# A ring of seven weight sets for the second expert layer, and its results fetched, added and stored tile by tile

## The chip, the cores and the metric

The kernel runs on one core of one Trainium2 chip. The metric is the device time of the whole program in microseconds (us), from the first instruction to the last, weights and inputs read from HBM and the result written back to it. One launch computes the whole reference.

## The reference, cut to what matters

The program is two layers of a graph network on 625 nodes with 256 features. Each layer is a graph convolution plus an attention mixer on the normalised nodes, added to the nodes, and then a layer of experts, added too. The change touches the last of these stages, the experts of the second layer: 64 experts, 256 to 512 to 256 features, two experts for each node.

```python
xf = x.reshape(-1, D)                      # 625 x 256, already normalised
logits = xf @ Wr + br                      # 625 x 64
topk_logits, topk_idx = jax.lax.top_k(logits, 2)
gates = jax.nn.softmax(topk_logits, axis=1)
combine = zeros((T, E)).at[arange(T)[:, None], topk_idx].add(gates)
out = zeros((T, 256))
for e in range(64):
    h = jax.nn.relu(xf @ W1[e] + b1[e])    # W1[e] is 256 x 512
    y = h @ W2[e] + b2[e]                  # W2[e] is 512 x 256
    out = out + combine[:, e:e + 1] * y
# the caller: x = x + experts(layernorm(x)), and x is the result of the program
```

## The kernel before

The kernel is written by engine: each engine has its own program, and semaphores tie them together. The order on an engine, and on the DMA queue that it issues to, is the order of its program. SP issues loads and stores on a queue of its own, ACT issues stores on another, POOL issues gathers (rows picked by an index) and plain loads on a third. Node tensors are cut in five tiles of 125 rows (`TP`, `NT`), so `x` is 125 partitions by 5 by 256.

The second expert layer works on pairs of experts, 32 of them, `s` from 0 to 31. Each expert has room for 64 nodes (`CAP`), so a pair is a block of 128 rows. First the normalised nodes are written to HBM (`xn_rows[1]`, L615, by SP), and the router finds for each of the 128 rows of each pair which node it is (`spots`, L2030). Then, for each pair:

- POOL gathers the 128 rows from HBM into one of four buffers (`gather_rows`, L658, `xe_loaded`).
- TensorE turns them (`turn_rows`, L1359), DVE copies them out of PSUM.
- TensorE multiplies by the first weights (`hidden`, L1370, eight matmuls), ACT copies the result (L1595), TensorE turns it (`turn_hidden`, L1379), DVE adds the bias and cuts at zero.
- TensorE multiplies by the second weights (`result`, L1393, sixteen matmuls), ACT copies the result and stores 128 rows to HBM (`ys`, L1603).

In step `s` of the TensorE loop stand `turn_hidden(s - 1)`, `turn_rows(s + 1)`, `hidden(s)`, `result(s - 1)`, in this order.

The weights of a pair are a set of two transfers of 1 MB: `ew[..][0]` for the first layer (w1 below), `ew[..][1]` for the second (w2). A ring of five sets lies in `arena` (`EW_AT`, `RING`). Sets 0 and 1 are loaded early. Sets 2 to 4 are loaded when the second graph convolution has finished with the arena (`c_out` at 14, L611 to L613), and the router runs after that. From pair 5 on, a buffer is loaded again when it has been used: SP loads w1 of pair `s` after `hidden(s - 5)` (L617, L618), POOL loads w2 of pair `s` after `result(s - 5)` (L738, L739), behind the gather of pair `s` in POOL's program.

The end of the kernel: when the last `ys` store has landed, POOL fetches for each node its two result rows, ten gathers of 125 rows (`fetch(ys)`, L665), five for the first expert of the nodes (`ya`) and then five for the second (`yb`). DVE adds five tiles when all of `ya` is there and five more when all of `yb` is there (`add_results`, L2154), then tests on a flag whether an expert had more than 64 nodes (it takes a slow way then; here it doesn't), and releases SP (L2461), which stores all five tiles of `x` in one transfer (L626) and waits for it.

Of the kernel before, what the change touches and what calls it, by code (L numbers as in the profile page):

```python
# [98 lines left out]
def gps_kernel(nc, a):  # L99
    with ExitStack() as ctx:  # L100
        def sb(name, shape, dt=F32):
            return ctx.enter_context(nc.sbuf_tensor(name, shape, dt))

        def sem(name):
# [31 lines left out]
        bcomb = sb("bcomb", [128, NH * NK])  # L136
        early = sb("early", [128, NT * 3 * DB // 2])
        b1rows = early[0:E1, 0:H1]
# [12 lines left out]
        wb = shared[:, 4096:8192].rearrange("p (s n) -> p s n", s=2)  # L151
        lwo = sb("lwo", [128, 2, KD, D])
        loopw = lwo[:, 0]
        wq = sb("wq", [128, KD, D])
        wkv = sb("wkv", [128, KD, 2 * D])
        wo = lwo[:, 1]
# [9 lines left out]
        xnT = sb("xnT", [128, KD, NP])  # L166
        xT2 = sb("xT2", [128, KD, NP])
        ya = sb("ya", [TP, NT, D])
# [7 lines left out]
        big = sb("big", [128, 8, NP])  # L176
        qphi = sb("qphi", [128, KD, NP])
        kphi_all = sb("kphi", [128, NT, D])
        kphi = kphi_all[0:TP]
# [11 lines left out]
                         for k in range(3))  # L191
# [98 lines left out]
        ew = [[arena[:, at:at + 2048].rearrange("p (e n) -> p e n", e=2) for at in pair] for pair in EW_AT]  # L290
        RING = len(EW_AT)

# [24 lines left out]
        ld_lists, ld_comp, ld_qkv, ld_wo = sem("ld_lists"), sem("ld_comp"), sem("ld_qkv"), sem("ld_wo")  # L317
        types_ready, types_mm, types_out = sem("types_ready"), sem("types_mm"), sem("types_out")
        coef_mm, coef_out, comp_ready, unit_mask = (sem("coef_mm"), sem("coef_out"), sem("comp_ready"),
                                                    sem("unit_mask"))  # L320
        row_ready, row_mm = sem("row_ready"), sem("row_mm")
        coef_wide, p_added = sem("coef_wide"), sem("p_added")
# [40 lines left out]
        xe_loaded = [sem(f"xe_loaded{i}") for i in range(4)]  # L363
        ew1_loaded = [sem(f"ew1_loaded{i}") for i in range(RING)]
        ew2_loaded = [sem(f"ew2_loaded{i}") for i in range(RING)]
        ew2_more = [sem(f"ew2_more{i}") for i in range(RING)]
# [3 lines left out]
        s_y, s_y_out = sem("s_y"), sem("s_y_out")  # L370
        y_got, sparse_done = [sem("y_got0"), sem("y_got1")], sem("sparse_done")
        o_ready, o_stored = sem("o_ready"), sem("o_stored")

# [83 lines left out]
        def _(sp):  # L457
# [153 lines left out]
            for s in range(2, RING):  # L611
                sp.dma_start(ew[s][0], w1v[s]).then_inc(ew1_loaded[s], 16)
                sp.dma_start(ew[s][1], w2v[s]).then_inc(ew2_loaded[s], 16)  # L613
            sp.wait_ge(norm_ready, 6)
            sp.dma_start(node_major(xn_rows[1].ap()), xn[:, :, :]).then_inc(xn_stored, 16)  # L615
            for s in range(RING, E1 // 2):
                sp.wait_ge(s_h, s - RING + 1)  # L617
                sp.dma_start(ew[s % RING][0], w1v[s]).then_inc(ew1_loaded[s % RING], 16)  # L618
            sp.wait_ge(sparse_done, 1)
            crowded = sp.value_load(overi[0:1, 0:1], min_val=0, max_val=1)  # L620
            with sp.If(crowded > 0):
                dense_weights(sp, 0, a["L1_ffn_W1"], a["L1_ffn_W2"], E1)
            with sp.Else():
                sp.nop()
            sp.wait_ge(o_ready, NT)
            sp.dma_start(node_major(a["out"]), x[:, :, :]).then_inc(o_stored, 16)  # L626
            sp.wait_ge(o_stored, 16)


        @block.gpsimd  # L630
        def _(pool):
# [108 lines left out]
            for q in range(3):  # L740
                pool.wait_ge(y_stored[q], 16 * ((E1 // 2 + 2 - q) // 3))
            fetch(ys)


        @block.tensor
        def _(pe):
# [30 lines left out]
            turned()  # L777
            pe.wait_ge(types_ready, 1)
            for u in range(NCU):
# [6 lines left out]
            pe.matmul(ps[0:EP, 3, 0:EG], ones[0:1, 0:EP], glow, start=True, stop=True).then_inc(ed_mm, 1)  # L786
            pe.wait_ge(comp_ready, 1)
            pe.wait_ge(types_out, 3)
# [27 lines left out]
            def list_rows():  # L816
                pe.wait_ge(row_ready, 1)
                pe.wait_ge(coef_out, 6)
                for h, n in ((0, 128), (1, 32)):
                    m = pe.transpose(ps[:, 6, h * 128:h * 128 + n], row128[0:n, h, :], ident[0:n, 0:n])  # L820
                m.then_inc(row_mm, 1)
# [541 lines left out]
            def hidden(s):  # L1363
                pe.wait_ge(ew1_loaded[s % RING], 16 * (s // RING + 1))
                pe.wait_ge(s_xT_out, s + 1)
                if s >= 2:
                    pe.wait_ge(s_h_out, s - 1)
                for k in range(KD):
                    for e in range(2):
                        m = pe.matmul(ps[64 * e:64 * e + 64, 2 + s % 2, :], xeT[:, s % 2, k, 64 * e:64 * e + 64],  # L1370
                                      ew[s % RING][0][:, e, k * H1:(k + 1) * H1], start=(k == 0), stop=(k == KD - 1))
                m.then_inc(s_h, 1)
# [10 lines left out]
            def result(s):  # L1383
                if s < RING:
                    pe.wait_ge(ew2_loaded[s], 16)
                else:
                    pe.wait_ge(ew2_more[s % RING], 16 * (s // RING))
                pe.wait_ge(s_hT_out, s + 1)
                if s >= 2:
                    pe.wait_ge(s_y_out, s - 1)  # L1390
                for k in range(4):
                    for e in range(2):
                        m = pe.matmul(ps[64 * e:64 * e + 64, 6 + s % 2, 0:D], hact[:, s % 2, k, 64 * e:64 * e + 64],  # L1393
                                      ew[s % RING][1][:, e, k * D:(k + 1) * D], start=(k == 0), stop=(k == 3))
                m.then_inc(s_y, 1)
# [13 lines left out]
            expert_bias(E1, b2e1)  # L1409
            pe.wait_ge(sparse_done, 1)  # L1410
            crowded = pe.value_load(overi[0:1, 0:1], min_val=0, max_val=1)
# [7 lines left out]
        def _(act):  # L1419
# [168 lines left out]
            sqrt_of(gmean[:, :], gmean[:, :], 9)  # L1588
            sqrt_of(rstd[:, :], rstd[:, :], 10)
            gates()  # L1590
            def keep_hidden(s):
# [13 lines left out]
            for s in range(E1 // 2 + 1):  # L1605
                if s < E1 // 2:
                    keep_hidden(s)
                if s:
                    keep_result(s - 1)
            act.wait_ge(sparse_done, 1)  # L1610
            crowded = act.value_load(overi[0:1, 0:1], min_val=0, max_val=1)
# [7 lines left out]
        def _(dve):  # L1619
# [72 lines left out]
            for h, n in enumerate(ROWCH):  # L1692
# [20 lines left out]
            tt(compblk[:, :, :], compk[:, :].unsqueeze(1).to_broadcast([CU * R0, CU, KC]),  # L1713
               sameunit[:, :].unsqueeze(2).to_broadcast([CU * R0, CU, KC]), ALU.mult).then_inc(comp_ready, 1)

            dve.wait_ge(ed_mm, 1)
            tt(types[:, :, :], ps[0:EP, 1, 0:EC].unsqueeze(2).to_broadcast([EP, EC, R0]),
               iota_f[0:EP, 0:R0].unsqueeze(1).to_broadcast([EP, EC, R0]), ALU.is_equal).then_inc(types_ready, 1)
            v.tensor_reduce(glow, ps[0:1, 2, 0:EC].rearrange("p (g u) -> p g u", u=GC), AX.X, ALU.min
# [21 lines left out]
            def edge_lists():  # L1741
                dve.wait_ge(ld_lists, 96)
                mark(v.tensor_copy(src16[:, :], srcpm))
                mark(v.tensor_copy(row128[:, 0, :], raw128[:, 0, :]))
                v.tensor_copy(row128[0:32, 1, :], raw128[0:32, 1, :]).then_inc(row_ready, 1)
                done(v.memset(dcmp[:, :], 0.0))
                mark(tt(dcmp[0:EP, 0:EC - 1], dpm[:, 0:EC - 1], dnx[:, 0:EC - 1], ALU.not_equal))
                done(tt(dcmp[0:EP - 1, EC - 1:EC], dpm[0:EP - 1, EC - 1:EC], dnx[0:EP - 1, EC - 1:EC], ALU.not_equal))
                v.tensor_scalar(aflag[:, :], dcmp[:, :], -BIG, None, ALU.mult).then_inc(lists_ready, 2)
                dve.wait_ge(lists_ready, 2)  # L1750
                done(v.memset(dcmp[:, :], 0.0))
                mark(tt(dcmp[0:EP, 0:EC - 1], dpm[:, 0:EC - 1], dnx[:, 0:EC - 1], ALU.is_gt))
                done(tt(dcmp[0:EP - 1, EC - 1:EC], dpm[0:EP - 1, EC - 1:EC], dnx[0:EP - 1, EC - 1:EC], ALU.is_gt))
                v.tensor_reduce(unsorted[:, :], dcmp[:, :], AX.X, ALU.add).then_inc(wide_out, 1)
# [393 lines left out]

            def add_results(n):

                for k in range(2):
                    dve.wait_ge(y_got[k], 80 * (n + 1))
                    for t in range(NT):
# [36 lines left out]

            done(add_results(0))

# [260 lines left out]
            expert_bias(E1)  # L2453
            add_results(1).then_inc(sparse_done, 1)
            dve.wait_ge(sparse_done, 1)
            crowded = dve.value_load(overi[0:1, 0:1], min_val=0, max_val=1)
# [35 lines left out]
```

## Time and profile before

| | us |
|---|---|
| three runs | 1009.72, 1010.34, 1012.81 |
| median | 1010.34 |
| the profiled execution | 1008.6 |
| its span, first to last instruction | 1006.6 |
| mean granted TensorE clock in it | 0.859 of full speed |

Busy in the span: TensorE 719.1 us (71%), DVE 481.3 (48%), POOL 197.0 (20%), ACT 161.2 (16%). The second expert layer takes about the last fifth of the span: its first gather is issued at 791.88 and its last `ys` store at 975.44, and the span ends at 1006.6. Times in the rows further down are microseconds from the start of the span.

### The profile page before, as it was taken

What the parts mean: (1) busy time and instruction counts of PE and PEld (TensorE: products, weight loads), DVE (VectorE), ACT (ScalarE), POOL (GpSimd) and SP (SyncE); (2) the same over time, 40 slices, a digit from 0 to 9 for tenths busy, and PEclk for the clock granted to TensorE, in tenths of its full rate; (3) what the DMA queues carried; (4) which work ended last, traced back from release to release, by engine and by line L of the source; (5) the groups of instructions that cost most, each with busy time, mean ns of one, the idle gap of its engine ahead of it and who ended that gap; (6) DMA issues with size and microseconds to landing.
All of it is one profiled execution on the core that took longest, in us unless ns stands there. A gap on an engine that the chain in (4) does not pass through costs nothing.

```text
span 1006.6 us, 13483 instructions
## 1 busy us (share of the span) xinstructions
PE 719.1 (71%) x4944; PEld 532.5 (53%) x4944; DVE 481.3 (48%) x1144; ACT 161.2 (16%) x355; POOL 197.0 (20%) x211
## 2 busy tenths in 40 slices
PE   2468757979979549999736988877034597888980
PEld 1355646868868448998634555534023354444440
DVE  7437888665562531111442457598465422222231
ACT  0301211124111003322000121111000021111110
POOL 3000000000000012221505445470200233323213
PEclk9988877999989659999567999889655599999995
DMA  3430100000000057996811445564160299999932
GB/s 110 96 125 1 49 1 2 1 2 1 2 1 3 25 183 264 326 326 212 236 41 51 127 122 149 142 172 123 37 251 25 73 348 411 410 411 409 410 122 74
DMA packets 84499, 147.74 MB, mean 147 GB/s; under 512 B 10961, under 2 KB 57641, under 8 KB 84428
## 3 DMA queue, kind: packets, MB, share of 16 engines
q1 hardware_dynamic: 58438, 84.97, 24.9%
q0 software_dynamic: 18336, 55.09, 16.3%
q10 hardware_dynamic: 7654, 6.75, 2.0%
q8 instruction: 43, 0.70, 0.3%
q14 instruction: 28, 0.23, 0.1%
HBM read 127.45 MB, written 19.31 MB: 146 GB/s over the span
## 4 chain that ended last, share of the span: by engine, by line
PE 49%; DVE 21%; DMA 13%; issue 4%; POOL 3%; DVEq 1%; ACT 1%; POOLq 0%; SPq 0%; ACTq 0%
DMA big<-xn_rows,spots 11%; PE ps L1259 6%; PE ps L1115 5%; PE ps L1129 5%; PE ps L920 5%; DVE arena L1628 3%; PE ps L807 3%; PE ps L1370 3%; PE ps L966 3%; PE ps L1393 2%; DVE arena L2357 2%; DVE ya L1628 2%; PE ps L931 2%; PE ps L906 2%; DVE big L1904 2%
## 5 line engine op out<-in xcount | busy, mean ns | idle before, releaser
L658 POOL DMA_INDIRECT big<-xn_rows,spots x46 | 45.1, 981 | 451.2 <-DVE spots L2030 429.4
L966 PE MATMUL ps<-big 125*128 125x144 bf16 x825 | 94.2, 241 | 20.0 <-DVE big L1628 11.6
L1628 DVE TENSOR_TENSOR arena<-arena,ps 125x400 f32 x110 | 57.8, 525 | 89.4 <-PE ps L968 79.2
L966 PEld LDWEIGHTS ps<-big 125*128 125x128 bf16 x825 | 84.2, 107 | 25.8 <-DVE big L1628 14.4
L1259 PE MATMUL ps<-arena,early 125*128 125x512 bf16 (+1 forms) x315 | 77.0, 401 | 21.7 <-DVE arena L2357 16.3
L968 PE MATMUL ps<-big 125*128 125x64 bf16 x825 | 92.1, 204 | 0.0
L968 PEld LDWEIGHTS ps<-big 125*128 125x128 bf16 x825 | 81.7, 104 | 6.4 <-issue 4.2
L1628 DVE TENSOR_TENSOR big<-ps,b1cols 128x512 f32<-128x512 f32 x32 | 22.1, 691 | 118.0 <-PE ps L1379 118.0
L2357 DVE TENSOR_TENSOR_SCAN arena<-arena,ps 128x512 f32<-128x512 bf16 (+1 forms) x41 | 51.5, 1257 | 47.2 <-PE ps L1275 35.9
L1370 PE MATMUL ps<-arena,big 128*64 128x512 f32 x256 | 66.7, 645 | 0.0
L1259 PEld LDWEIGHTS ps<-arena,early 125*128 125x128 bf16 x315 | 31.0, 104 | 62.5 <-DVE arena L2357 19.6
L1393 PE MATMUL ps<-arena,big 128*64 128x256 f32 x512 | 60.7, 379 | 1.3 <-issue 1.3
L1904 DVE TENSOR_SCALAR big<-iota,srcf 125x640 bf16<-125x640 f16 x165 | 57.7, 379 | 0.0
L920 PE MATMUL ps<-arena,xn 125*128 125x250 f32 (+1 forms) x240 | 50.9, 361 | 8.0 <-ACT tmpf L1464 6.7
L1115 PE MATMUL ps<-big,arena 128*128 128x128 f32 x448 | 54.1, 280 | 2.3 <-DVE big L2118 2.3
L1115 PEld LDWEIGHTS ps<-big,arena 128*128 128x128 f32 x448 | 53.7, 197 | 3.5 <-issue 2.9
L1393 PEld LDWEIGHTS ps<-arena,big 128*64 128x64 f32 x512 | 37.0, 137 | 33.8 <-issue 20.1
L717 POOL DMA_INDIRECT lwo<-btab,srcs x40 | 39.6, 991 | 67.3 <-issue 48.2
L1473 ACT COPY picks<-big 125x624 bf16<-125x624 bf16 x55 | 37.9, 707 | 83.9 <-DVE big L1628 83.5
L1129 PE MATMUL ps<-arena,big 128*128 128x256 f32 x224 | 50.5, 379 | 0.0
L920 PEld LDWEIGHTS ps<-arena,xn 125*128 125x128 f32 x240 | 41.2, 199 | 14.0 <-ACT tmpf L1464 8.1
L717 POOL DMA_INDIRECT kphi<-btab,srcs x40 | 41.2, 1031 | 34.2 <-PE ps L1265 23.5
(353 smaller groups left out, 1119.7 us busy)
## 6 DMA issues: line engine op xcount, KB each, us to landing
arena<-in_L_ffn_W_dram SPq DMA_DIRECT2D x53, 1024.0 KB, 9.6
arena<-in_L_ffn_W_dram POOLq DMA_DIRECT2D x39, 1024.0 KB, 13.5
rtab<-arena SPq DMA_DIRECT2D x40, 256.0 KB, 3.7
arena<-new_node SPq DMA_DIRECT2D x40, 128.0 KB, 3.3
ys<-big ACTq DMA_DIRECT2D x32, 128.0 KB, 7.1
arena<-src_list SPq DMA_DIRECT2D x20, 125.0 KB
arena<-in_L_mix_W_dram SPq DMA_DIRECT2D x2, 1024.0 KB, 7.2
fys<-big ACTq DMA_DIRECT2D x14, 128.0 KB, 3.6
```

Of the source, the lines that this page charges most:

```text
L717: pool.indirect_dma_start(fetched[i % 2][:, 4 * h + j, :], None, btab.ap(), bass.IndirectOffsetOnAxis(ap=srcs[:, c:c + 1].bitcast(U32), ax ...
L920: m = pe.matmul(ps[:, 6, 0:(t1 - t0) * TP], xn[:, s, c * 128:(c + 1) * 128], adj5[:, b, s, t0 * TP:t1 * TP], start=(s == 0), stop=(s == NT ...
L966: pe.matmul(psflat[:, at:at + K2 * WIN], ohs[:, s, u, t * TP:t * TP + 128], pieces[:, 0:K2 * WIN], start=first and t % 2 == 0, stop=False, ...
L968: m = pe.matmul(psflat[:, at + K1 * WIN:at + K2 * WIN], ohs[:, s, u, t * TP:t * TP + 128], pieces[:, K2 * WIN:KC * WIN], start=False, stop ...
L1115: m = pe.matmul(ps[:, 2 + 2 * (c % 2) + h, m_ * 128:(m_ + 1) * 128], fw1[:, c % 2, k, (4 * h + m_) * 128:(4 * h + m_ + 1) * 128], fxT[:, c ...
L1129: m = pe.matmul(ps[:, 6 + c % 2, 0:D], fh[:, c % 2, k, :], fw2[:, c % 2, k, :], start=(k == 0), stop=(k == 7))
L1259: m = pe.matmul(ps[:, 6 + b % 2, 0:n], split[:, t, k, :], onehot[:, i % 2, t, h * MB:h * MB + n], start=(k == 0 and t == 0), stop=(k == 2 ...
L1370: m = pe.matmul(ps[64 * e:64 * e + 64, 2 + s % 2, :], xeT[:, s % 2, k, 64 * e:64 * e + 64], ew[s % RING][0][:, e, k * H1:(k + 1) * H1], st ...
L1393: m = pe.matmul(ps[64 * e:64 * e + 64, 6 + s % 2, 0:D], hact[:, s % 2, k, 64 * e:64 * e + 64], ew[s % RING][1][:, e, k * D:(k + 1) * D], s ...
L1628: return v.tensor_tensor(out, p, q, op)
L1904: return v.tensor_scalar(ohs[:, s, u, :], iota16[0:EP, :], col, None, ALU.is_equal)
L2357: v.tensor_tensor_scan(runs[:, b % 2, 0:n], arep[:, b % 4, 0:n], ps[:, 6 + b % 2, 0:n], runs[:, (b - 1) % 2, MB - 1:MB] if b else -3e38, A ...
```

## The change

The ring gets seven sets. The two more lie in buffers that earlier stages have finished with: w1 of set 5 in the first eight rows of the bias and norm rows (`rows`), w2 of set 5 in the weights of the mixers (`mixw`, which now holds what were `lwo`, `wq` and `wkv`), w1 of set 6 in `turned2` (what were `xT2` and `qphi`), w2 of set 6 in `kept2` (what were `kphi` and `early`). Since `kphi` is used until the router has placed the nodes, SP waits for `spots_out` before it loads w2 of set 6; the other three new transfers are issued with those of sets 2 to 4. The store of the normalised nodes moves from SP to ACT. The gathers of the end are issued tile by tile, both experts of a tile behind one another; DVE adds a tile when its two gathers have landed, and SP stores each tile by itself. SP reads the flag of full experts before the end, and the final wait for `o_ready` is left to the slow way. Some semaphores are merged (`types_ready`, `comp_ready` and `row_ready` become counts of `edges_ready`; the new sets use semaphores of earlier loads with an offset).

```diff
-        early = sb("early", [128, NT * 3 * DB // 2])
+        kept2 = sb("kept2", [128, NT * D + NT * 3 * DB // 2])
+        early = kept2[:, NT * D:NT * D + NT * 3 * DB // 2]
...
-        lwo = sb("lwo", [128, 2, KD, D])
+        mixw = sb("mixw", [128, 5 * KD * D])
+        lwo = mixw[:, 0:2 * KD * D].rearrange("p (a c d) -> p a c d", a=2, c=KD)
         loopw = lwo[:, 0]
-        wq = sb("wq", [128, KD, D])
-        wkv = sb("wkv", [128, KD, 2 * D])
+        wq = mixw[:, 2 * KD * D:3 * KD * D].rearrange("p (c d) -> p c d", c=KD)
+        wkv = mixw[:, 3 * KD * D:5 * KD * D].rearrange("p (c d) -> p c d", c=KD)
...
-        xT2 = sb("xT2", [128, KD, NP])
+        turned2 = sb("turned2", [128, 2 * KD * NP])
+        xT2 = turned2[:, 0:KD * NP].rearrange("p (c n) -> p c n", c=KD)
...
-        RING = len(EW_AT)
+        ew.append([rows[:, 0:8, :].rearrange("p (e a) d -> p e (a d)", e=2),
+                   mixw[:, 0:2048].rearrange("p (e n) -> p e n", e=2)])
+        ew.append([turned2[:, 0:2048].rearrange("p (e n) -> p e n", e=2),
+                   kept2[:, 0:2048].rearrange("p (e n) -> p e n", e=2)])
+        RING = len(ew)
...
+        y_tile = ((y_got[0], 80), (y_got[1], 80), (xe_loaded[0], 8 * E1 // 4), (xe_loaded[1], 8 * E1 // 4),
+                  (xe_loaded[2], 8 * E1 // 4))
...
             for s in range(2, RING):
                 sp.dma_start(ew[s][0], w1v[s]).then_inc(ew1_loaded[s], 16)
-                sp.dma_start(ew[s][1], w2v[s]).then_inc(ew2_loaded[s], 16)
-            sp.wait_ge(norm_ready, 6)
-            sp.dma_start(node_major(xn_rows[1].ap()), xn[:, :, :]).then_inc(xn_stored, 16)
+                if s < RING - 1:
+                    sp.dma_start(ew[s][1], w2v[s]).then_inc(ew2_loaded[s], 16)
+            sp.wait_ge(xn_stored, 32)
+            sp.wait_ge(spots_out, 2)
+            sp.dma_start(ew[RING - 1][1], w2v[RING - 1]).then_inc(ew2_loaded[RING - 1], 16)
             for s in range(RING, E1 // 2):
                 sp.wait_ge(s_h, s - RING + 1)
                 sp.dma_start(ew[s % RING][0], w1v[s]).then_inc(ew1_loaded[s % RING], 16)
-            sp.wait_ge(sparse_done, 1)
             crowded = sp.value_load(overi[0:1, 0:1], min_val=0, max_val=1)
             with sp.If(crowded > 0):
+                sp.wait_ge(sparse_done, NT)
                 dense_weights(sp, 0, a["L1_ffn_W1"], a["L1_ffn_W2"], E1)
+                sp.wait_ge(o_ready, NT)
+                sp.dma_start(node_major(a["out"]), x[:, :, :]).then_inc(o_stored, 16)
+                sp.wait_ge(o_stored, 16)
             with sp.Else():
-                sp.nop()
-            sp.wait_ge(o_ready, NT)
-            sp.dma_start(node_major(a["out"]), x[:, :, :]).then_inc(o_stored, 16)
-            sp.wait_ge(o_stored, 16)
+                for t in range(NT):
+                    sp.wait_ge(sparse_done, t + 1)
+                    sp.dma_start(a["out"][t * TP:(t + 1) * TP, :], x[:, t, :]).then_inc(o_stored, 16)
+                sp.wait_ge(o_stored, 16 * NT)
...
-            fetch(ys)
+            for t in range(NT):
+                for k in range(2):
+                    pool.indirect_dma_start((ya, yb)[k][:, t, :], None, ys.ap(),
+                                            bass.IndirectOffsetOnAxis(ap=get[:, k, t:t + 1], axis=0)
+                                            ).then_inc(y_tile[t][0], 16)
...
-            pe.wait_ge(types_ready, 1)
+            pe.wait_ge(edges_ready, 3)
...
             sqrt_of(rstd[:, :], rstd[:, :], 10)
+            act.wait_ge(norm_ready, 6)
+            act.dma_start(node_major(xn_rows[1].ap()), xn[:, :, :]).then_inc(xn_stored, 16)
             gates()
...
             expert_bias(E1)
-            add_results(1).then_inc(sparse_done, 1)
-            dve.wait_ge(sparse_done, 1)
+            for t in range(NT):
+                dve.wait_ge(y_tile[t][0], y_tile[t][1] + 32)
+                done(v.scalar_tensor_tensor(out=x[:, t, :], in0=ya[:, t, :], scalar=gate[:, t, 2:3], in1=x[:, t, :],
+                                            op0=ALU.mult, op1=ALU.add))
+                v.scalar_tensor_tensor(out=x[:, t, :], in0=yb[:, t, :], scalar=gate[:, t, 3:4], in1=x[:, t, :],
+                                       op0=ALU.mult, op1=ALU.add).then_inc(sparse_done, 1)
+            dve.wait_ge(sparse_done, NT)
```

## Rows read from the trace of the kernel before

**Rows 1.** Waits between 775 and 1007: who waited for whom, total, times, longest

```profile
PE ps L1359 <- DMA big<-xn_rows,spots: 25.8, 21, 4.3
```

**Rows 2.** Stretches of 5 us: busy time by engine, granted clock, DMA share, GB/s

```profile
750.00:755.00 5.00, 0.00 (x0) 0.00 (x0) 4.90 (x6) 0.00 (x0) 0.00 (x0) 0.50 0.18 70
...
805.00:810.00 5.00, 5.00 (x34) 2.43 (x32) 1.45 (x3) 0.96 (x2) 1.58 (x2) 0.95 0.53 180
...
850.00:855.00 5.00, 4.55 (x30) 2.47 (x30) 0.61 (x2) 0.96 (x2) 0.80 (x2) 1.00 1.03 410
...
960.00:965.00 5.00, 5.00 (x36) 2.63 (x34) 1.45 (x3) 0.96 (x2) 0.00 (x0) 1.00 0.53 202
...
1000.00:1005.00 5.00, 0.00 (x0) 0.00 (x0) 0.00 (x0) 0.00 (x0) 0.00 (x0) 0.50 0.32 110
```

**Rows 3.** DMA issues between 775 and 985: count, size, median us to landing

```profile
arena<-in_L_ffn_W_dram SPq DMA_DIRECT2D x27, 1024.0 KB, 10.5
arena<-in_L_ffn_W_dram POOLq DMA_DIRECT2D x27, 1024.0 KB, 17.6
ys<-big ACTq DMA_DIRECT2D x32, 128.0 KB, 7.1
big<-xn_rows,spots POOLq DMA_INDIRECT x32, 17.3
```

**Rows 4.** Timeline of TensorE in the pair loop, first weights: start, duration

```profile
808.65 1.94 PE L1370 MATMUL ps<-arena,big 128*64 128x512 f32 x8
...
826.70 1.94 PE L1370 MATMUL ps<-arena,big 128*64 128x512 f32 x8
...
832.14 1.94 PE L1370 MATMUL ps<-arena,big 128*64 128x512 f32 x8
...
938.55 3.63 PE L1370 MATMUL ps<-arena,big 128*64 128x512 f32 x8
...
944.75 1.94 PE L1370 MATMUL ps<-arena,big 128*64 128x512 f32 x8
...
967.42 1.94 PE L1370 MATMUL ps<-arena,big 128*64 128x512 f32 x8
```

**Rows 5.** Timeline before and at the start of the pair loop

```profile
733.85 0.38 SPq L612 DMA_DIRECT2D arena<-in_L_ffn_W_dram  x1
...
758.69 0.30 SPq L615 DMA_DIRECT2D xn_rows<-xn  x1
...
795.16 0.70 PE L1359 MATMUL ps<-ident,big 128*128 128x128 f32 x2 [4.28 <-DMA big<-xn_rows,spots]
...
808.12 0.75 POOL L739 DMA_DIRECT2D arena<-in_L_ffn_W_dram  x1 [8.74 <-PE ps L1393]
...
808.32 0.40 PE L1359 MATMUL ps<-ident,big 128*128 128x128 f32 x2
```

**Rows 6.** The end, chain of waits: start, length

```profile
975.44 1.70 DMA ys<-big
```

**Rows 7.** The end, timeline

```profile
978.01 1.24 POOL L665 DMA_INDIRECT ya<-ys,get  x1 [24.01 <-DMA ys<-big]
...
988.52 2.13 DVE L2154 SCALAR_TENSOR_TENSOR x<-ya,gate,x 125x256 f32<-125x256 f32 x5 [7.29 <-DMA ya<-ys,get]
988.61 1.19 POOL L665 DMA_INDIRECT yb<-ys,get  x1 [0.31 <-issue]
...
991.64 1.20 POOL L665 DMA_INDIRECT yb<-ys,get  x1 [0.30 <-issue]
995.93 2.07 DVE L2154 SCALAR_TENSOR_TENSOR x<-yb,gate,x 125x256 f32<-125x256 f32 x5 [5.29 <-DMA yb<-ys,get]
998.93 0.06 DVE L2461 MEMSET scr<- 128x1 f32 x1 [0.92 <-DVE x L2154]
999.29 0.35 SPq L626 DMA_DIRECT2D out_dram<-x  x1
```

**Rows 8.** Waits of SP's queue between 690 and 1007

```profile
SPq L100 <- DMA out_dram<-x: 6.5, 1, 6.5
```

More of the change, by code:

```diff
@@ L176, in gps_kernel @@
         big = sb("big", [128, 8, NP])
-        qphi = sb("qphi", [128, KD, NP])
-        kphi_all = sb("kphi", [128, NT, D])
+        qphi = turned2[:, KD * NP:2 * KD * NP].rearrange("p (c n) -> p c n", c=KD)
+        kphi_all = kept2[:, 0:NT * D].rearrange("p (t d) -> p t d", t=NT)
         kphi = kphi_all[0:TP]
@@ L317, in gps_kernel @@
         ld_lists, ld_comp, ld_qkv, ld_wo = sem("ld_lists"), sem("ld_comp"), sem("ld_qkv"), sem("ld_wo")
[L318 to L321, printed above, removed]
+        types_mm, types_out = sem("types_mm"), sem("types_out")
+        coef_mm, coef_out, unit_mask = sem("coef_mm"), sem("coef_out"), sem("unit_mask")
+        row_mm = sem("row_mm")
         coef_wide, p_added = sem("coef_wide"), sem("p_added")
@@ L363, in gps_kernel @@
         xe_loaded = [sem(f"xe_loaded{i}") for i in range(4)]
-        ew1_loaded = [sem(f"ew1_loaded{i}") for i in range(RING)]
-        ew2_loaded = [sem(f"ew2_loaded{i}") for i in range(RING)]
+        ew1_loaded = [sem(f"ew1_loaded{i}") for i in range(5)] + [ld_x, ld_basis]
+        ew2_loaded = [sem(f"ew2_loaded{i}") for i in range(5)] + [ld_wo, xn_stored]
+        ew1_before = [0] * 5 + [16, 16]
+        ew2_before = [0] * 5 + [16, 32]
         ew2_more = [sem(f"ew2_more{i}") for i in range(RING)]
@@ L786, in _ @@
             pe.matmul(ps[0:EP, 3, 0:EG], ones[0:1, 0:EP], glow, start=True, stop=True).then_inc(ed_mm, 1)
-            pe.wait_ge(comp_ready, 1)
+            pe.wait_ge(edges_ready, 2)
             pe.wait_ge(types_out, 3)
@@ L816, in list_rows @@
             def list_rows():
-                pe.wait_ge(row_ready, 1)
+                pe.wait_ge(edges_ready, 4)
                 pe.wait_ge(coef_out, 6)
@@ L1363, in hidden @@
             def hidden(s):
-                pe.wait_ge(ew1_loaded[s % RING], 16 * (s // RING + 1))
+                pe.wait_ge(ew1_loaded[s % RING], ew1_before[s % RING] + 16 * (s // RING + 1))
                 pe.wait_ge(s_xT_out, s + 1)
@@ L1384, in result @@
                 if s < RING:
-                    pe.wait_ge(ew2_loaded[s], 16)
+                    pe.wait_ge(ew2_loaded[s], ew2_before[s] + 16)
                 else:
@@ L1409, in _ @@
             expert_bias(E1, b2e1)
-            pe.wait_ge(sparse_done, 1)
+            pe.wait_ge(sparse_done, NT)
             crowded = pe.value_load(overi[0:1, 0:1], min_val=0, max_val=1)
@@ L1609, in _ @@
                     keep_result(s - 1)
-            act.wait_ge(sparse_done, 1)
+            act.wait_ge(sparse_done, NT)
             crowded = act.value_load(overi[0:1, 0:1], min_val=0, max_val=1)
@@ L1713, in _ @@
             tt(compblk[:, :, :], compk[:, :].unsqueeze(1).to_broadcast([CU * R0, CU, KC]),
-               sameunit[:, :].unsqueeze(2).to_broadcast([CU * R0, CU, KC]), ALU.mult).then_inc(comp_ready, 1)
+               sameunit[:, :].unsqueeze(2).to_broadcast([CU * R0, CU, KC]), ALU.mult).then_inc(edges_ready, 1)
             dve.wait_ge(ed_mm, 1)
             tt(types[:, :, :], ps[0:EP, 1, 0:EC].unsqueeze(2).to_broadcast([EP, EC, R0]),
-               iota_f[0:EP, 0:R0].unsqueeze(1).to_broadcast([EP, EC, R0]), ALU.is_equal).then_inc(types_ready, 1)
+               iota_f[0:EP, 0:R0].unsqueeze(1).to_broadcast([EP, EC, R0]), ALU.is_equal).then_inc(edges_ready, 1)
             v.tensor_reduce(glow, ps[0:1, 2, 0:EC].rearrange("p (g u) -> p g u", u=GC), AX.X, ALU.min
@@ L1744, in edge_lists @@
                 mark(v.tensor_copy(row128[:, 0, :], raw128[:, 0, :]))
-                v.tensor_copy(row128[0:32, 1, :], raw128[0:32, 1, :]).then_inc(row_ready, 1)
+                v.tensor_copy(row128[0:32, 1, :], raw128[0:32, 1, :]).then_inc(edges_ready, 1)
                 done(v.memset(dcmp[:, :], 0.0))
@@ L2147, in _, with add_results @@
             rest_of_blocks(dve, lambda: run_blocks(NFULL, NBLK))
-            def add_results(n):
+            def add_results():
                 for k in range(2):
-                    dve.wait_ge(y_got[k], 80 * (n + 1))
+                    dve.wait_ge(y_got[k], 80)
                     for t in range(NT):
@@ L2189, in _ @@
             dve.wait_ge(p_out, 2)
-            done(add_results(0))
+            done(add_results())
             layernorm(xn, x)
```

## The prediction

> **What bounds the kernel now.** I read the page first, by slices: over its last fifth the DMA engines are full for most of the time and TensorE is not, so I went on to the stages that the change touches. The waits of that stretch come next: TensorE stood 25.8 us, in 21 pieces, before `turn_rows`, for gathered rows [rows 1]. The reader is to see that it waits there and not at `hidden` or `result`, so neither w1 nor w2 is what comes last. The stretches tell why the gathers are late: the link runs at 410 GB/s, busy share 1.03, in the middle of the loop [rows 2]. A pair moves two transfers of 1024 KB, a gather and a `ys` store of 128 KB each [rows 3], 2.36 MB, which at 410 GB/s take 5.76 us. The timeline gives the pace of TensorE itself. From 808.65 to 826.70 lie four pairs, 4.51 us each, on weights loaded ahead. From 832.14 to 938.55 lie 18 pairs, 5.91 us each. From 944.75 to 967.42 lie five, 4.53 us each [rows 4]. So the loop is bound by TensorE, then by the link, then by TensorE again, and 18 x 1.40 = 25.2 us are the wait of [rows 1].
>
> Landing times say who gets the link. A w1 lands 10.5 us after its issue, well inside the five pairs that SP has for it. On POOL's queue a w2 takes 17.6 us and a gather 17.3 [rows 3], since the gather of pair s + 1 stands behind w2 of pair s. SP's stream keeps up; POOL's falls behind.
>
> Then the end, by timeline and chain. The last `ys` store lands 1.70 us after its issue [rows 6], the ten gathers follow at about 1.5 us each, the last begins at 991.64, its rows are there at 995.93, five adds take 2.07, the branch on the flag 0.92, and SP stores from 999.29 [rows 7] and waits 6.5 us more [rows 8]. From 995.93 to the end of the span, 1006.6, that is 10.7 us in which nothing else runs.
>
> **The change: the ring.** Two sets more are there when the loop begins. Three of their four transfers go with the load at 733.85, which now ends soon after 750 (share 0.18 from 750 to 755) [rows 5, 2]; 3 x 1.05 MB at 410 GB/s add 7.7 us, to about 759. Nothing is needed of them before the loop, 36 us later; without that cover they would cost their 7.7. The fourth, w2 of set 6, goes out once the nodes are placed, at about 791.
>
> What leaves the loop: four transfers of 2.56 us, 10.2 us of link. Not all of it comes off the time. While TensorE waits, the gathers behind w2 decide, and SP's stream simply runs two pairs further ahead with its two sets: it takes the same share of the link as before. So in the middle only the two w2 count, 2 x 2.56 = 5.1 us. The two w1 come back where SP runs dry: its last load follows `hidden(24)` and not `hidden(26)`. From then on POOL has the link, and the rows show the pace that follows, 4.53 in place of 5.91 [rows 4]: two pairs by 1.4 are 2.8 us. Sum 7.9 us. The floor is far: at 4.51 a pair TensorE could give back all 25 us.
>
> What it costs. In POOL's program the gather of pair 7 comes before w2 of pair 7, and that gather waits for `turn_rows(3)`, done at 808.72. With 0.98 for the gather and 0.3 between, the first w2 goes out at 810.0, not at 808.12 [rows 5], 1.9 us later. The link was half busy then (0.53 from 805 to 810 [rows 2]) and w1 goes on, so I charge 1.9 x 0.53 = 1.0. w2 of set 6 shares the link with the first gathers, for which TensorE waits until 795.16 [rows 5]. If they share evenly, each of the first two gathers, 131 KB, lands 0.3 us later; if they stand behind it, 2.6 us. I take 0.3, as the two are on different queues and the rows show w1 and w2 served side by side. The ring gives 7.9 - 1.3 = 6.6 us. Bounds: all 10.2 at most; 5.1 - 1.9 - 2.6 = 0.6 at least.
>
> **The end.** POOL still issues ten gathers, in another order, so the last rows come at 995.93 again. Four tiles are added and stored by then: a tile takes POOL 3.0 us, DVE about 1.0. After it:
> - two dependent adds instead of five, each about 0.4 to 0.5 by [rows 7]: 1.0 us;
> - from DVE's release to SP's issue 0.3 (998.99 to 999.29), with no test of the flag between, as SP has made it before;
> - the store of one tile. The old one took 0.35 + 6.5 = 6.85 us [rows 7, 8] for 640 KB at 110 GB/s [rows 2], so 5.8 of data and 1.05 beside. A fifth of the data is 1.16, plus 1.05: 2.2 us. The nearest other row, a `ys` store, took 1.70 for 128 rows [rows 6]. Should the tile before still be in the way, it is 1.2 more. I take 2.2, for these are the same 125 rows;
> - 0.5 to the end of the span.
>
> Together 4.0 in place of 10.7: 6.7 us, between 5.5 and 7.2.
>
> The busy share of that last store is 0.32 [rows 2], five engines of sixteen. The Trainium skill, "DMA: Bandwidth & Descriptors", section "Why a DMA increments its semaphore by 16 and not by 1", states that a transfer runs on the largest number of engines up to 16 that divides its outer dimension, which for 125 partitions gives 5. By that the 2.2 stands; by the `ys` row, with 128 partitions on 16 engines, the end would give 7.2.
>
> **Edits that I cost at nothing.** The store of the normalised nodes on ACT: SP issued it at 758.69 [rows 5], ACT stands idle there, and `spots` are not read before 791; behind it on ACT are only the gates, which wait till then. Without that cover: its 0.3 us of issue. SP's new wait for `spots_out` has w2 of set 6 and w1 of pair 7 behind it; the latter waits for `hidden(0)` in any case, which runs after the first turn at 795.16. The merged semaphores count steps that DVE does in the same order. The new buffers are read with the same shapes.
>
> **Rivals.**
> 1. *The ring gives nothing.* SP's stream takes what is freed, and the gathers come as late as before. For it: the gathers and w2 land at 17 us with w1 at 10.5 [rows 3]. Against: the two w2 need not be moved at all. Only the end counts: 1010.3 - 6.7 = 1003.6.
> 2. *All four transfers count.* If SP's stream is slowed along with POOL's in the long first phase, its lead is no cost in the middle. 10.2 + 6.7 give 993.4. Against: w1 lands steadily in 10.5 us.
> 3. *Slower: the four gather buffers become the bound.* Gather s goes out after `turn_rows(s - 4)`, so a pair can't be shorter than a quarter of landing time plus the 1.3 us of issue. At 17.3 that is 4.7 us, under 5.91. With more transfers outstanding the landing may grow. To lose the 6.7 of the end and 3 us more, some 18 pairs must take 0.54 longer, 6.45 us, so a landing of 24.5 us. It would end at 1013.4. Against: more w2 ahead only means an earlier issue, and the link's rate sets the queue.
> 4. *The end isn't shortened.* The adds of four tiles now run among POOL's gathers. If each held up POOL for its 0.5 us, 8 x 0.5 = 4 us go from the end's 6.7, and the time is 1001. Against: a gather beside five adds, at 988.61, took 1.19 us, like the others [rows 7]. The Trainium skill, same page, section "SWDGE vs HWDGE vs iDMA", warns of such a lock between DVE in its two-port mode and POOL's descriptor writes; the trace shows none with these adds.
> 5. *It does nothing*: the loop loses at its start, by the 1.9 and the 2.6, what it gains, and the stores of the end queue up on five engines, 5 x 2.2 = 11 us. Then 1010. Against: the stores go out 3.0 us apart.
>
> **How the numbers follow.** 6.6 + 6.7 = 13.3 us. The profiled execution took 1008.6, so it would take 995.3; the median of the runs lies 1.7 above it, so I forecast 997.0. Chances: forecast 0.70, rival 1 0.12, rival 2 0.08, rival 3 0.03, rival 4 0.04, rival 5 0.03. The sums of the bounds are 0.6 + 5.5 = 6.1 and 10.2 + 7.2 = 17.4, so 1004.2 and 992.9; I give 992.5 to 1003.0, which leaves out most of rivals 1, 3 and 5. A measurement of this kernel tells 0.3%, 3 us, from no change. Faster by more 0.94, within it 0.03, slower 0.03.
>
> **What would show it.** In the profile after: the first wait for gathered rows some pairs later than the one at 832.14; total wait for them near 19 us instead of 25.8; last `result` at about 968, not 975; the pace of 4.5 from pair 24 on; last add to end of span 3.0 us. The forecast is wrong if the pairs in the middle take more than 5.9 us, if w1 lands far later than 10.5 us (then the gain is larger), or if the tile stores land later than 2.5 us after issue.

## The result and the profile after

The changed kernel takes 994.88 us (median of four runs, 993.72 to 997.83) against 1010.38, now the median of four runs too, a ratio of 0.9847 with a 95% interval of 0.9819 to 0.9874. That is 15.5 us faster; the forecast was 997.0, in a range of 992.5 to 1003.0. The span of the profiled execution is 991.8 us, 14.8 shorter.

To see where the 14.8 us come from, three points are set side by side: the moment when the nodes are placed (`spots`, after which the gathers start), the end of the last result of the pair loop, and the end of the span. The timeline of the kernel before has for the first two, and for the first weights of pairs 0 and 1:

```profile
790.91 0.19 DVE L2030 CAST spots<-ps 128x32 uint32<-128x32 f32 x1 [4.57 <-PE ps L1041]
...
796.99 3.68 PE L1370 MATMUL ps<-arena,big 128*64 128x512 f32 x8
802.85 3.23 PE L1370 MATMUL ps<-arena,big 128*64 128x512 f32 x8
...
973.05 1.95 PE L1393 MATMUL ps<-arena,big 128*64 128x256 f32 x16 [1.29 <-issue]
```

The timeline of the changed kernel (L1389 is `hidden`, L1412 `result`, L1378 `turn_rows`):

```profile
789.13 0.19 DVE L2051 CAST spots<-ps 128x32 uint32<-128x32 f32 x1 [4.57 <-PE ps L1060]
...
794.88 1.13 PE L1378 MATMUL ps<-ident,big 128*128 128x128 f32 x4 [5.78 <-DMA big<-xn_rows,spots]
796.25 3.68 PE L1389 MATMUL ps<-arena,big 128*64 128x512 f32 x8 [0.25 <-DVE big L2456]
801.53 1.94 PE L1389 MATMUL ps<-arena,big 128*64 128x512 f32 x8
...
806.05 1.94 PE L1389 MATMUL ps<-arena,big 128*64 128x512 f32 x8
...
851.18 1.94 PE L1389 MATMUL ps<-rows,big 128*64 128x512 f32 x8
856.84 1.94 PE L1389 MATMUL ps<-turned,big 128*64 128x512 f32 x8
863.11 1.94 PE L1389 MATMUL ps<-arena,big 128*64 128x512 f32 x8
...
936.99 1.94 PE L1389 MATMUL ps<-rows,big 128*64 128x512 f32 x8
941.51 1.94 PE L1389 MATMUL ps<-turned,big 128*64 128x512 f32 x8
...
964.95 1.95 PE L1412 MATMUL ps<-arena,big 128*64 128x256 f32 x16 [1.29 <-issue]
```

From the placed nodes to the last result, called the loop below, it was 790.91 to 975.00, 184.1 us, and is 789.13 to 966.90, 177.8: 6.3 us shorter. From there to the end of the span it was 31.6 and is 24.9: 6.7 shorter. The other 1.8 us were there before the loop began: the first load of the ring, right after the second graph convolution, was issued at 733.85 [rows 5] and is issued at 732.05. Up to there the change alters only where some buffers lie and which semaphores are counted, and in the ten profiles of this study that load is issued between 732.05 and 736.23 us, so 1.8 us lie within the scatter.

Inside the loop the picture is not the forecast one. TensorE keeps its own pace up to 851.18, pair 12, six pairs longer than before [rows 4]. Then come 13 pairs from 856.84 to 936.99, 6.17 us each, more than the 5.91 of before, and from 936.99 on it is 4.5 again. The waits for gathered rows add up to 21.8 us in 13 pieces, of which 5.8 are the one before the first turn, where [rows 1] had 25.8 in 21, of which 4.3 were that one [rows 5]. Without it they are 16.0 against 21.5 us, 5.5 less:

```profile
PE ps L1378 <- DMA big<-xn_rows,spots: 21.8, 13, 5.8
```

The DMA issues of the loop, with the median us to landing; against [rows 3] a w1 into the arena takes 14.5 and not 10.5, and a w2 22.8 and not 17.6:

```profile
arena<-in_L_ffn_W_dram SPq DMA_DIRECT2D x19, 1024.0 KB, 14.5
arena<-in_L_ffn_W_dram POOLq DMA_DIRECT2D x19, 1024.0 KB, 22.8
...
big<-xn_rows,spots POOLq DMA_INDIRECT x32, 17.3
```

Taken by stretch, SP's loads of w1 land after these times, first those issued from 840 to 855, then those from 915 to 930; the third line is the gathers issued from 870 to 885:

```profile
DMA to landing us min/median/max: 18.4/18.9/19.5
...
DMA to landing us min/median/max: 9.9/10.3/10.4
...
DMA to landing us min/median/max: 23.9/23.9/23.9
```

And the stretches, as in [rows 2]:

```profile
750.00:755.00 5.00, 0.00 (x0) 0.00 (x0) 4.73 (x14) 0.07 (x1) 0.00 (x0) 0.50 1.02 409
...
800.00:805.00 5.00, 4.39 (x30) 2.43 (x30) 1.45 (x3) 1.15 (x2) 0.94 (x1) 0.97 0.92 252
...
865.00:870.00 5.00, 3.58 (x28) 2.10 (x26) 1.54 (x3) 0.96 (x2) 0.54 (x2) 1.00 1.03 409
...
950.00:955.00 5.00, 5.00 (x35) 2.85 (x34) 1.53 (x4) 1.06 (x3) 0.00 (x0) 1.00 0.14 49
...
990.00:991.00 1.00, 0.00 (x0) 0.00 (x0) 0.00 (x0) 0.00 (x0) 0.00 (x0) 0.50 0.35 105
```

The load ahead now fills the link up to 755 and is done before 760, well before 790. The link's rate in the loop is the same, 409 against 410 GB/s. So the loop moves its bytes at the same rate, three transfers fewer since these came before it. The link falls idle soon after 950 (share 0.14 from 950 to 955), some 16 us before the last result, so part of the bytes came sooner than TensorE needed them.

The end, in the timeline (L759 gathers, L2477 and L2479 adds, L641 stores), and the wait of SP's queue:

```profile
976.80 12.28 SPq L641 DMA_DIRECT2D out_dram<-x  x5
...
983.67 1.20 POOL L759 DMA_INDIRECT yb<-ys,get  x1 [0.31 <-issue]
...
987.79 0.48 DVE L2477 SCALAR_TENSOR_TENSOR x<-ya,gate,x 125x256 f32<-125x256 f32 x1 [1.83 <-DMA yb<-ys,get]
988.31 0.48 DVE L2479 SCALAR_TENSOR_TENSOR x<-yb,gate,x 125x256 f32<-125x256 f32 x1
```

```profile
SPq L638 <- DMA out_dram<-x: 2.3, 1, 2.3
```

From the last gathered rows to the end of the span it is 987.79 to 991.8, 4.0 us, against 10.7 by [rows 7].

### The profile page after: what moved, and what is told of

The parts are those of the page before. It is cut to its first block, busy times and chain, and to the rows that moved or that the text cites. A ratio compares the mean times of both kernels' runs of the same rounds, so it can differ in the third digit from the quotient of the medians.

```text
span 991.8 us, 13487 instructions
## 1 busy us (share of the span) xinstructions
PE 716.5 (72%) x4944; PEld 531.5 (54%) x4944; DVE 481.9 (49%) x1144; ACT 161.2 (16%) x355; POOL 196.3 (20%) x209
## 4 chain that ended last, share of the span: by engine, by line
PE 50%; DVE 21%; DMA 13%; issue 4%; POOL 3%; DVEq 1%; ACT 1%; POOLq 0%; SPq 0%; ACTq 0%
DMA big<-xn_rows,spots 10%; PE ps L1278 6%; PE ps L1134 5%; PE ps L1148 5%; PE ps L939 5%; DVE arena L1649 4%; PE ps L826 3%; PE ps L1389 3%; PE ps L985 3%; PE ps L1412 3%; DVE arena L2378 2%; DVE ya L1649 2%; DVE big L1925 2%; PE ps L950 2%; PE ps L925 2%
## 5 line engine op out<-in xcount | busy, mean ns | idle before, releaser
L985 PE MATMUL ps<-big 125*128 125x144 bf16 x825 | 93.9, 241 | 19.6 <-DVE big L1649 11.7
L1278 PE MATMUL ps<-arena,kept 125*128 125x512 bf16 (+1 forms) x315 | 77.3, 403 | 21.6 <-DVE arena L2378 16.6
L1278 PEld LDWEIGHTS ps<-arena,kept 125*128 125x128 bf16 x315 | 31.1, 104 | 62.6 <-DVE arena L2378 19.9
L732 POOL DMA_INDIRECT mixw<-btab,srcs x40 | 39.8, 996 | 67.1 <-issue 47.7
L1389 PE MATMUL ps<-arena,big 128*64 128x512 f32 x192 | 51.2, 658 | 0.3 <-DVE big L2456 0.3
L732 POOL DMA_INDIRECT kept<-btab,srcs x40 | 41.2, 1030 | 34.3 <-PE ps L1284 23.6
L1412 PE MATMUL ps<-arena,big 128*64 128x256 f32 x384 | 46.1, 382 | 1.3 <-issue 1.3
L1590 ACT COPY arena<-ps 128x512 f32<-128x512 f32 (+2 forms) x42 | 23.6, 570 | 134.6 <-PE ps L1294 99.4
```

Of the source, the lines that this page charges most:

```text
L732: pool.indirect_dma_start(fetched[i % 2][:, 4 * h + j, :], None, btab.ap(), bass.IndirectOffsetOnAxis(ap=srcs[:, c:c + 1].bitcast(U32), ax ...
L985: pe.matmul(psflat[:, at:at + K2 * WIN], ohs[:, s, u, t * TP:t * TP + 128], pieces[:, 0:K2 * WIN], start=first and t % 2 == 0, stop=False, ...
L1278: m = pe.matmul(ps[:, 6 + b % 2, 0:n], split[:, t, k, :], onehot[:, i % 2, t, h * MB:h * MB + n], start=(k == 0 and t == 0), stop=(k == 2 ...
```

## The experiments

Theory A, formed on the trace after: while both weight queues have work, the link serves SP's and POOL's evenly. POOL's queue carries a w2 and a gather per pair, 1.18 MB; in 6.17 us that is 191 GB/s. Half of what the `ys` stores leave, (410 - 0.13 MB / 6.17 us) / 2, is 194. SP's queue needs less, 1.05 MB, 5.4 us at that rate, so its w1 run ahead of need while the gathers come late. The landings of w1 bear it out: the one issued at 858.8 lands 19.6 us later, the one issued at 908.5, eight loads on, 11.9 us later, so one lands every 5.25 us, 200 GB/s on SP's queue beside 191 on POOL's. Rival B: the four gather buffers set the pace, (23.9 + 1) / 4 = 6.2. Rival C: the link's total sets the end, whatever the order.

**Ring of five, new end.** The three added transfers and the late one are gone:

```diff
-        RING = len(ew)
+        RING = 5
...
-                if s < RING - 1:
-                    sp.dma_start(ew[s][1], w2v[s]).then_inc(ew2_loaded[s], 16)
-            sp.wait_ge(xn_stored, 32)
-            sp.wait_ge(spots_out, 2)
-            sp.dma_start(ew[RING - 1][1], w2v[RING - 1]).then_inc(ew2_loaded[RING - 1], 16)
+                sp.dma_start(ew[s][1], w2v[s]).then_inc(ew2_loaded[s], 16)
```

> The changed kernel with a ring of five sets again; the new end stays. If ring and end add up, the time lies 6.3 us above the changed kernel, the length that its pair loop lost from the placing of the nodes to the last result (184.1 to 177.8 us), so about 1001, 9 to 10 us under the kernel before, of which 6.7 are the end and the rest what the first 730 us of a run happen to give. If the ring gives nothing and only the end counts, the time equals the changed kernel's, 995. In the profile the pairs that wait take 5.9 us, from pair 7 or 8 on, as before.

Measured: 1003.35 us, ratio to before 0.9942 (0.9917 to 0.9967), 2 us more than forecast. The waiting pairs take 5.9 us, from pair 7 on, as forecast. Its timeline:

```profile
789.33 0.19 DVE L2047 CAST spots<-ps 128x32 uint32<-128x32 f32 x1 [4.57 <-PE ps L1056]
...
973.13 1.95 PE L1408 MATMUL ps<-arena,big 128*64 128x256 f32 x16 [1.29 <-issue]
```

The loop takes 185.75 us, 1.7 more than in the profile of before, which has the same loop: so much a single profile scatters. By the medians the two sets are worth 8.5 us, by these loops 8.0, by before and after 6.3.

**Old end, ring of seven.** `fetch(ys)`, the adds by fives, the test and one store are put back:

```diff
+            fetch(ys)
...
+            add_results(1).then_inc(sparse_done, NT)
...
+            sp.wait_ge(sparse_done, NT)
             crowded = sp.value_load(overi[0:1, 0:1], min_val=0, max_val=1)
...
+            sp.wait_ge(o_ready, NT)
+            sp.dma_start(node_major(a["out"]), x[:, :, :]).then_inc(o_stored, 16)
```

> The changed kernel with the old end: five gathers for the first expert, five for the second, adds after each five, the test of the flag, one store of 625 KB. If ring and end add up, 6.7 us above the changed kernel, about 1001.5, and from the arrival of the last gathered rows to the end 10.7 us instead of 4. If part of the end's gain came from the loop (gathers issued into a quieter link), less than 5 us above. The loop should be that of the changed kernel, about 177.8 us.

Measured: 1002.0 us, ratio 0.9924 (0.9899 to 0.9949), so the end is worth 7.1 us. The loop takes 177.4 us (791.77 to 969.16). The last gathered rows come at 990.12 and the span ends at 1000.7, 10.6 us:

```profile
990.12 2.07 DVE L2168 SCALAR_TENSOR_TENSOR x<-yb,gate,x 125x256 f32<-125x256 f32 x5 [5.58 <-DMA yb<-ys,get]
993.47 0.35 SPq L638 DMA_DIRECT2D out_dram<-x  x1
```

Ring and end add up as far as can be measured: the product of the two ratios is 0.9866, the whole change has 0.9847, with an interval of 0.9819 to 0.9874.

**w2 of set 6 after the first turns.**

```diff
-            sp.wait_ge(spots_out, 2)
+            sp.wait_ge(s_xT, 2)
             sp.dma_start(ew[RING - 1][1], w2v[RING - 1]).then_inc(ew2_loaded[RING - 1], 16)
```

> The changed kernel, with w2 of set 6 issued only when TensorE has turned the rows of the first two pairs. In the changed kernel the first turn comes 5.75 us after the nodes are placed, against 4.25 before. If that transfer stands in the way of the first gathers, the first turn is back at 4.3 us and the first matmul of the loop comes 1 us earlier; the whole gains 0 to 1 us, as the link has the same bytes to move. If the new buffers or ACT's store delay the gathers, the first turn stays at 5.7.

Measured: 992.98 us, ratio 0.9824 (0.9773 to 0.9875), not to be told from the change. The profile tells more:

```profile
792.36 0.19 DVE L2051 CAST spots<-ps 128x32 uint32<-128x32 f32 x1 [4.57 <-PE ps L1060]
...
796.73 0.70 PE L1378 MATMUL ps<-ident,big 128*128 128x128 f32 x2 [4.41 <-DMA big<-xn_rows,spots]
```

The first turn comes 4.4 us after the nodes are placed, in place of 5.75. So it was that transfer which stood in the way of the first gathers. The loop takes 176.25 us (792.36 to 968.61), 1.5 less, which is within the scatter.

**One queue for all weights.** SP issues w1 and w2 of a pair, in the order of need; POOL's queue has gathers alone:

```diff
                 sp.dma_start(ew[s % RING][0], w1v[s]).then_inc(ew1_loaded[s % RING], 16)
+                sp.wait_ge(s_y, s - RING + 1)
+                sp.dma_start(ew[s % RING][1], w2v[s]).then_inc(ew2_more[s % RING], 16)
...
-                if s < RING:
-                    continue
-                pool.wait_ge(s_y, s - RING + 1)
-                pool.dma_start(ew[s % RING][1], w2v[s]).then_inc(ew2_more[s % RING], 16)
```

> The changed kernel with all weights of the ring issued by SP in the order of need (w1 of a pair, then its w2), and only gathers on POOL's queue. Theory: in the changed kernel the link is shared evenly by the two queues while both have work, so POOL's queue, which has 1.18 MB per pair, takes 6.2 us per pair, and SP's w1 run ahead of their need. Then one queue in the order of need brings the first wait of TensorE to pair 20 or later, gathers land within 5 us, and the loop ends 8 to 9 us sooner: about 986. Rival: the link's total decides, then the loop ends at the same time within 1 us. Second rival: SP's program, which now waits for the result of a pair before it can issue the next w1, starves the link; then the rate falls below 400 GB/s in the middle and the time is longer.

Measured: 984.56 us, ratio 0.9741 (0.9691 to 0.9791), 10.3 us under the changed kernel. Its loop takes 168.8 us (793.26 to 962.02), 9.0 less. The two ends of the loop, and between them `hidden` from pair 19 on:

```profile
793.26 0.19 DVE L2049 CAST spots<-ps 128x32 uint32<-128x32 f32 x1 [4.57 <-PE ps L1058]
...
886.59 1.94 PE L1387 MATMUL ps<-rows,big 128*64 128x512 f32 x8
892.64 1.94 PE L1387 MATMUL ps<-turned,big 128*64 128x512 f32 x8 [1.47 <-DMA turned<-in_L_ffn_W_dram]
898.24 1.94 PE L1387 MATMUL ps<-arena,big 128*64 128x512 f32 x8 [1.01 <-DMA arena<-in_L_ffn_W_dram]
904.02 1.94 PE L1387 MATMUL ps<-arena,big 128*64 128x512 f32 x8 [1.20 <-DMA arena<-in_L_ffn_W_dram]
...
960.07 1.95 PE L1410 MATMUL ps<-arena,big 128*64 128x256 f32 x16 [1.29 <-issue]
```

its gathers, which now land in 5.7 us, where 5 were forecast, on a link as full as before, and two stretches:

```profile
big<-xn_rows,spots POOLq DMA_INDIRECT x32, 5.7
```

```profile
900.00:905.00 5.00, 3.81 (x30) 2.21 (x28) 1.45 (x3) 0.96 (x2) 0.95 (x1) 1.00 1.03 407
...
955.00:960.00 5.00, 3.78 (x28) 1.91 (x24) 1.12 (x2) 0.96 (x2) 0.00 (x0) 1.00 0.27 102
```

TensorE waits at `hidden` now, for weights, first in pair 20, and a waiting pair takes 5.8 us: the 5.76 that the bytes of a pair take at 410 GB/s. Rival C falls: same bytes, same rate, another order, 9 us. The starving of the link is not seen (407 GB/s). The bytes are through at about the same time as in the changed kernel, some 162 us after the nodes are placed (idle soon after 955, and there soon after 950); but 16 us of the loop are left then in the changed kernel and about 6 here. The edit does two things at once, it ends the even shares of w1 and w2 and it takes the gathers out from behind w2; no run parts the two.

**w1 issued two pairs later.**

```diff
-                sp.wait_ge(s_h, s - RING + 1)
+                sp.wait_ge(s_h, s - RING + 3)
```

> The changed kernel, with each w1 issued two pairs later (after the first matmuls of pair s - 5 and not s - 7), so that SP's queue has two transfers fewer waiting. If the link is shared evenly while both queues have work, POOL's queue gets no more than before in the middle, where pairs stay at 6.2 us, and SP runs dry two pairs later: 1.5 to 3 us longer in the loop, 996 to 998. Rival: SP's queue, by its depth, takes bandwidth from POOL's; then the waiting pairs come under 5.9 us and the time falls by 3 us or more.

Measured: 998.95 us, ratio 0.9892 (0.9851 to 0.9933). That is 1 us more than forecast. The loop takes 179.7 us (793.14 to 972.87), 1.9 more than that of the changed kernel, little above the scatter, and the pace of 4.5 is back at pair 28 and not 26, two pairs later as forecast. The waiting pairs keep their pace, 6.2 us:

```profile
867.10 1.94 PE L1389 MATMUL ps<-arena,big 128*64 128x512 f32 x8
873.31 1.94 PE L1389 MATMUL ps<-arena,big 128*64 128x512 f32 x8
```

The run does not settle whether the depth of SP's queue holds POOL's back, since the queue was hardly shallower there: the w1 issued from 840 to 855 land in 17.9 us, against 18.9 in the changed kernel.

```profile
DMA to landing us min/median/max: 16.9/17.9/18.8
```

The trace of the changed kernel speaks against it: from 858.8 to 908.5 the landing of w1 falls from 19.6 to 11.9 us, so ever fewer of them are outstanding, and the pairs take 6.2 us all the while.

**Six gather buffers.** Two more in `big`, the waits and counts changed accordingly:

```diff
-        xe = [flat[:, at:at + D] for at in (0, D, 2 * D, 4096)]
+        xe = [flat[:, at:at + D] for at in (0, D, 2 * D, 4096, 4096 + D, 4096 + 2 * D)]
...
-                if s >= 4:
-                    pool.wait_ge(s_xT, s - 3)
-                gather_rows(xe[s % 4], 1, s, xe_loaded[s % 4])
+                if s >= 6:
+                    pool.wait_ge(s_xT, s - 5)
+                gather_rows(xe[s % 6], 1, s, xe_loaded[s % 6])
```

> The changed kernel with six buffers for gathered rows in place of four, so that a gather, and the w2 behind it in POOL's program, are issued two pairs earlier. If the even share of the link sets the pace, waiting pairs still take 6.1 to 6.2 us and landing times grow by about as much as the issue comes earlier; the loop gains 1 to 2 us. Rival: the four buffers set the pace (landing of 23.9 us plus the issue, over four pairs, is 6.2); then the pace comes under 5.5 us and the loop gains 5 us or more, to below 990.

Measured: 996.44 us, ratio 0.9882 (0.9845 to 0.9918), the time of the changed kernel within its interval. The loop takes 177.2 us, 0.6 less, where 1 to 2 were forecast. The gathers issued from 870 to 885 land in 30.7 us and not 23.9, but the pace of waiting pairs stays at 6.2:

```profile
927.16 1.94 PE L1390 MATMUL ps<-arena,big 128*64 128x512 f32 x8
933.38 1.94 PE L1390 MATMUL ps<-arena,big 128*64 128x512 f32 x8
```

Rival B falls: the landing time was the effect of the pace and not its cause.

**One queue, ring of five.** The edits of the first and the fourth run together.

> All weights of the ring on SP's queue in the order of need, with a ring of five sets and the new end. If the order in which the link serves is worth what the run with seven sets and one queue showed (9 us in the loop), five sets in this order do as well as seven on two queues: loop about 177 us, time 995, within 2 us. If the order only pays with seven sets, the time is that of the ring of five, 1003.

Measured: 997.82 us, ratio 0.9879 (0.9824 to 0.9934), runs from 992.17 to 1001.58. The loop takes 179.9 us, 3 more than forecast and 5.8 less than a ring of five on two queues. Against that ring's 185.75 us, the order alone gives 5.8, two more sets alone 8.0, and both together 17.0, more than their sum. But for the first gathers, the waits are for weights:

```profile
PE ps L1383 <- DMA arena<-in_L_ffn_W_dram: 22.6, 20, 1.6
```

**One queue, and w2 of set 6 late.** The edits of the third and the fourth run together.

> Seven sets, one queue in the order of need, and w2 of set 6 issued after the first two turns: both edits together. If they add up, the first turn comes 4.4 us after the nodes are placed and the loop takes 167.5 to 168.5 us: 983 to 984.5. If the delayed transfer now stands before the first w1 of the loop on the same queue and costs what it saves, the time is that of one queue alone, 984.6.

Measured: 986.52 us, ratio 0.9788 (0.9748 to 0.9827); loop 168.3 us against 168.8. The first turn comes 4.2 us after the nodes are placed, but the time is that of one queue alone: nothing that can be measured. The best version of this study is one queue with seven sets, about 984.6 us.

## Why the prediction was right, point by point

In the profile the gain less the 1.8 us ahead of the loop is 13.0 us, where 13.3 were forecast: 6.7 at the end and 6.3 in the loop; the forecast had 6.7 and 6.6.

**The end** was right in its size: 4.0 us for the stretch that took 10.7, as forecast. The two adds took 1.0. SP's last store landed 2.3 us after its issue was done, 2.6 from the start of the issue, where 2.2 was reckoned; against that SP issued it at 988.8, at once when the add was done, where 0.3 was reckoned, so the two errors nearly cancel. While that store runs alone, from 990 to 991, the share is 0.35, again about five engines of sixteen (0.31). POOL's gathers of the end begin about 1.5 us apart as before (969.92 to 983.67, nine steps), so the rival of the lock did not come.

**The ring** gave 6.3 us where 6.6 were forecast, and 8.0 and 8.5 by the other two comparisons. That the total came so close is in part luck. Of the 6.3 us, 5.5 come from the pairs after the second, that is from shorter waits (6.9 were forecast, 7.9 less 1.0); 1.9 come from the clock, which no term had: from `hidden` of pair 0 to that of pair 2 it is 9.80 us and not 11.66; and 1.0 is lost before the first `hidden` (0.3 was charged). The terms did not stand as they were set up:

- "SP's stream keeps up; POOL's falls behind" failed in the changed kernel. With nothing to wait for, TensorE used w1 at 4.51 us a set, faster than an even share of the link brings it (5.4 us a set), and the landing of w1 rose to about 19 us before it fell to 10.3. Rival 2 had this right, in part; its 10.2 us did not come.
- "In the middle only the two w2 count", at 5.91 us a pair, is off in the pace: 6.17, since SP's queue, with loads outstanding, took its half, 200 GB/s, while POOL's needed more than half. "The same share of the link as before" would have been 1.05 MB in 5.91 us, 177.
- "SP runs dry" was to show from pair 24; the pace of 4.5 starts at pair 26, as before [rows 4]. So the 2.8 us of that term did not come. What stands in its place is the later onset of the waits, pair 13 and not 7.
- The charge for w2 of set 6 beside the first gathers was 0.3; the run without it shows 1.4 at the first turn. By the start of `hidden` of pair 2 the loss was made up: in the changed kernel the granted clock is 0.97 from 800 to 805 (`hidden` of pair 1 takes 1.94 us), where before that `hidden` took 3.23 and the granted clock was 0.50 there. It is so in all seven profiles with seven sets (9.0 to 9.8 us from `hidden` of pair 0 to that of pair 2) and in none of the three with five (11.7). Why the clock rose sooner, no run here was made to tell.
- "18 x 1.40 = 25.2 us are the wait of [rows 1]" matches by chance: 4.3 of the 25.8 us there are the wait before the first turn, ahead of these pairs.

What was to show the forecast wrong was partly there: pairs in the middle over 5.9 us, and w1 far later than 10.5. The one costs, the other gains.

**The rivals.** That the ring gives nothing is refuted by the ring of five (8.5 us). The slower one, by the gather buffers, had its landing time of 24 us, close to the 24.5 that it set as its point, and a pace above that of before; but six buffers left the pace where it was, so these were not the bound.

The Trainium skill, "DMA: Bandwidth & Descriptors", section "Queues, rings and completion order", says that each DMA engine goes round-robin between the queues that have work for it. The pace of 6.17 us, 191 against 194 GB/s, agrees. The same page, section "Issuing engines are not separate DMA queues", says that issuing from several engines saves only the sequencer's time. For the rate these traces agree (409 and 407 GB/s). That nothing else depends on it does not hold here: the choice of the queue that carries w2 moved the time by 10.3 us.

## What to carry to other kernels

When the link is the bound, look at the order in which it serves as well as at the buffers: here two loaded queues got even shares, whatever each needed, and small urgent transfers behind large ones on a queue waited for them. Put the bulk on one queue in the order of need and the small gathers on another: here that took 9.0 us off the loop with seven sets and 5.8 with five, and it needs no memory; two further sets of 2 MB took off 8.0 on two queues and 11.1 on one. At the end of a kernel, count what runs alone after the last data has come, and cut the last store to the last piece.

## What was not expected of the hardware

A gather of 128 KB, alone on its queue, landed in 5.7 us (median) while another queue kept the link at 407 GB/s; behind a w2 on its own queue it took 17.3 (median), and 23.9 in the middle of the loop. One transfer of 1 MB, issued 0.7 us before the first gathers on another queue, put off their use by 1.4 us.
